# Eight dense experts instead of six, packed in columns of 256, with two token tiles behind the routed loop and each scatter issued ahead of a gather

### Which function is being tuned?

```python
x = x + attn_a(layernorm(x)); x = x + ffn(layernorm(x))
x = x + attn_b(layernorm(x)); x = x + ffn(layernorm(x))

def ffn(x):                                        # x: 2048 x 256
    probs = softmax(x @ gate_weight.T)             # 32 experts
    topv, topi = top_k(probs, 8)
    topv = topv / topv.sum(-1)
    active = (topv * alpha >= 0.05) | fallback     # the likeliest expert, where none is left
    w = topv * active / (topv * active).sum(-1)
    combine = zeros.at[tokens, topi].add(w)
    for e in range(32):                            # INTER = 96
        g, u = split(x @ gate_up[e].T, 2)
        acc = acc + (silu(g) * u) @ down[e].T * combine[:, e]
```

### What does the change do?

Eight experts, the last eight of the 32, are dense. Their 768 hidden columns are cut in three passes of 256 instead of three of 192: the weights are laid out so that one pass has 256 gate columns and 256 up columns side by side, and the hidden columns are turned and multiplied down as two full pieces of 128 rows. As the cuts no longer fall between experts, the routing weight is applied in pieces by expert (`segments`): three, four and three a tile instead of two a pass. For the first pass, ScalarE applies it in 48 small operations, where GpSimd did it in four. The routed lists hold 24 experts instead of 28 places of which two were empty. One dense tile fewer goes beside the loop, none ahead of it, and two behind it, both at a time, with their own buffers. In GpSimd's loop each scatter is issued ahead of the gather of eight blocks later; before, it was behind it.

```diff
@@ -31,15 +31,16 @@
 J = T // P
 LOW = 64
 HIGH = T // LOW
-ND = 6
-FIRST = 4
-ES = E - FIRST
+ND = 8
+DC = 2 * P
+ES = E - ND
 PARTS = ES * HIGH // P
 BLOCKS = T * TOPK // P + ES + 16
 EBITS = (E - 1).bit_length()
 TROWS = T + P
 XC = D + E
 NACC = 2
+BEHIND = 2
 BIG = 3.0e38
 
 HEADS = 32
...
@@ -191,8 +193,8 @@
         low1h = sb("low1h", [P, 2, PARTS, LOW, 4], F16)
         pad_to_scaled = sb("pad_to_scaled", [P, 4 * NT * E - PARTS * LOW * 4])
         act = per_expert("act")
-        dense_g = sb("dense_g", [P, 2, 2, INTER])
-        dense_u = sb("dense_u", [P, 2, 2, INTER])
+        dense_g = sb("dense_g", [P, 2, DC])
+        dense_u = sb("dense_u", [P, 2, DC])
         two = sb("logit_prob", [P, 2 * NT * E])
         logit, prob = (two[:, n * NT * E:(n + 1) * NT * E].rearrange("p (t e) -> p t e", e=E) for n in range(2))
         act_bf = per_expert("act_bf", BF16, ES)
...
@@ -521,9 +524,9 @@
             return (b.word >> (EBITS * b.in_word)) & (E - 1)
 
         PX, PDG, PGU, PDY, PH = 0, 1, (2, 5), 3, 4
-        BESIDE = NT - 2
+        BESIDE = NT - BEHIND - 1
         MIN_STEPS = BESIDE + 1
-        EARLY_UNITS, BEFORE_RANKS = NT, 10
+        EARLY_UNITS, BEFORE_RANKS = NT, 8
 
         class EarlyUnit:
 
...
@@ -533,22 +536,51 @@
         class DenseTile:
 
             def __init__(self, g):
-                self.g, self.turn, self.t = g, g + 1, NT - 1 if isinstance(g, int) and g < 0 else g
+                self.g, self.t, self.ring, self.banks = g, g, 0, (PDG, PDY, PH)
 
             def pe(self, n):
-                return EARLY_UNITS + 6 * self.turn + n
+                return EARLY_UNITS + 6 * self.g + n
 
             def act(self, n):
-                return EARLY_UNITS + 5 * self.turn + n
+                return EARLY_UNITS + 5 * self.g + n
 
             def dve(self, n):
-                return 3 * self.turn + n
-
-        def in_front(beside_tiles):
+                return 3 * self.g + n
+
+        class BehindTile:
+
+            def __init__(self, j):
+                self.g, self.t, self.j, self.ring = None, NT - BEHIND + j, j, j
+                self.banks = ((PDG, PDY, PH), (PGU[0], PGU[1], PX))[j]
+
+            def nth(self, n):
+                return BEHIND * (n - 1) + self.j + 1 if n > 0 else 0
+
+            def pe(self, n):
+                return EARLY_UNITS + 6 * (NT - BEHIND) + self.nth(n)
+
+            def act(self, n):
+                return EARLY_UNITS + 5 * (NT - BEHIND) + self.nth(n)
+
+            def dve(self, n):
+                return 3 * (NT - BEHIND) + self.nth(n)
+
+        def behind(beside_tiles):
 
             for c in range(RING):
                 for f in beside_tiles.get(c, ()):
-                    f(DenseTile(-1))
+                    for j in range(BEHIND):
+                        f(BehindTile(j))
+
+        def dense_cols(p):
+
+            return slice(ES * GU + p * 2 * DC, ES * GU + (p + 1) * 2 * DC)
+
+        def segments(p):
+
+            at = range(p * DC, (p + 1) * DC)
+            cuts = [at[0]] + [n for n in at[1:] if n % INTER == 0] + [at[-1] + 1]
+            return [(a - p * DC, b - p * DC, ES + a // INTER) for a, b in zip(cuts, cuts[1:])]
 
         def pipeline(eng, steps, stages, words=False, beside_tiles={}, written_out=False):
 
...
@@ -616,7 +648,7 @@
                 if d.k >= 4:
                     eng.wait_ge(F.dense_act, d.k - 3)
                 for k in range(KC):
-                    ins = eng.matmul(ps[:, d.bank, 0:2 * GU], xnT[:, k, d.t * P:(d.t + 1) * P], wgu_sb[:, k, 0:2 * GU],
+                    ins = eng.matmul(ps[:, d.bank, :], xnT[:, k, d.t * P:(d.t + 1) * P], wgu_sb[:, k, dense_cols(0)],
                                      start=k == 0, stop=k == KC - 1)
                 ins.then_inc(F.dense_pe, 1)
 
...
@@ -666,27 +698,28 @@
                                      start=q == 0, stop=q == PARTS - 1)
             ins.then_inc(F.made, 1)
 
-            eng.wait_ge(s_wd, 16)
-            eng.wait_ge(F.dense_pool, EARLY_UNITS + NT // U)
+            eng.wait_ge(s_wd, 32)
+            eng.wait_ge(F.dense_pool, EARLY_UNITS + NT)
 
             def dense_gate_up(p):
                 def run(d):
                     wait_past(eng, F.dense_added, d.dve(-1) if p == 1 else d.dve(1))
                     for k in range(KC):
-                        ins = eng.matmul(ps[:, PDG, 0:2 * GU], xnT[:, k, d.t * P:(d.t + 1) * P],
-                                         wgu_sb[:, k, p * 2 * GU:(p + 1) * 2 * GU], start=k == 0, stop=k == KC - 1)
+                        ins = eng.matmul(ps[:, d.banks[0], :], xnT[:, k, d.t * P:(d.t + 1) * P],
+                                         wgu_sb[:, k, dense_cols(p)], start=k == 0, stop=k == KC - 1)
                     ins.then_inc(F.dense_pe, 1)
                 return run
 
             def dense_turn_h(p):
                 def run(d):
-                    turned = RING * d.g + p - 1
-                    wait_past(eng, F.hT, turned)
+                    if d.g is not None:
+                        wait_past(eng, F.hT, RING * d.g + p - 1)
                     if p > 0:
                         eng.wait_ge(F.dense_added, d.dve(p))
+                    wait_past(eng, F.dense_act, d.act((0, 2, 4)[p]) if p > 0 or d.g is None or d.g > 0 else 0)
                     for e in range(2):
-                        h = early_h[:, d.t, e * INTER:(e + 1) * INTER] if p == 0 else dense_h[:, p - 1, e, :]
-                        ins = eng.transpose(ps[0:INTER, PH, (1 + e) * P:(2 + e) * P], h, ident[:, :])
+                        h = early_h[:, d.t, e * P:(e + 1) * P] if p == 0 else dense_h[:, d.ring, p - 1, e * P:(e + 1) * P]
+                        ins = eng.transpose(ps[:, d.banks[2], (1 + e) * P:(2 + e) * P], h, ident[:, :])
                     ins.then_inc(F.dense_pe, 1)
                 return run
 
...
@@ -704,7 +737,6 @@
 
             beside_tiles = {0: (dense_gate_up(1), dense_turn_h(0)), 1: (dense_down(0), dense_gate_up(2), dense_turn_h(1)),
                             2: (dense_down(1), dense_turn_h(2)), 3: (dense_down(2),)}
-            in_front(beside_tiles)
             steps = loaded(eng, F)
 
             def turn_x(b):
...
@@ -759,9 +792,8 @@
             def early_out(d):
                 eng.wait_ge(F.dense_pe, d.k + 1)
                 wait_past(eng, F.dense_pool, d.k - 1)
-                gu = ps[:, d.bank, 0:2 * GU].rearrange("p (e g n) -> p e g n", e=2, g=2)
-                eng.activation(dense_g[:, d.ring, :, :], gu[:, :, 0, :], ACT.Silu)
-                eng.activation(dense_u[:, d.ring, :, :], gu[:, :, 1, :], ACT.Copy).then_inc(F.dense_act, 1)
+                eng.activation(dense_g[:, d.ring, :], ps[:, d.bank, 0:DC], ACT.Silu)
+                eng.activation(dense_u[:, d.ring, :], ps[:, d.bank, DC:], ACT.Copy).then_inc(F.dense_act, 1)
 
             for k in range(EARLY_UNITS):
                 early_out(EarlyUnit(k))
...
@@ -772,21 +804,25 @@
                 eng.activation(tok1h[:, n % 2, :, 0:h, :], high1h[:, n % 2, :, 0:h, :], ACT.Copy,
                                scale=cc("tok1")[:, t:t + 1])\
                    .then_inc(F.tok1h, 1)
+            eng.wait_ge(F.told, F.CW)
+            eng.wait_ge(F.dense_pool, EARLY_UNITS)
+            for t in range(NT):
+                for lo, hi, e in segments(0):
+                    ins = eng.activation(early_h[:, t, lo:hi], early_h[:, t, lo:hi], ACT.Copy, scale=cw[:, t, e:e + 1])
+                ins.then_inc(F.dense_pool, 1)
             def dense_silu(p):
                 def run(d):
                     eng.wait_ge(F.dense_pe, d.pe(2 * p - 1))
-                    gu = ps[:, PDG, 0:2 * GU].rearrange("p (e g n) -> p e g n", e=2, g=2)
-                    eng.activation(dense_s[:, :, :], gu[:, :, 0, :], ACT.Silu).then_inc(F.dense_act, 1)
+                    eng.activation(dense_s[:, d.ring, :], ps[:, d.banks[0], 0:DC], ACT.Silu).then_inc(F.dense_act, 1)
                 return run
 
             def dense_copy_h(p):
                 def run(d):
                     eng.wait_ge(F.dense_pe, d.pe((2, 4, 5)[p]))
-                    eng.activation(dense_hT[:, p, :], ps[0:INTER, PH, P:3 * P], ACT.Copy).then_inc(F.dense_act, 1)
+                    eng.activation(dense_hT[:, d.ring, p, :], ps[:, d.banks[2], P:3 * P], ACT.Copy).then_inc(F.dense_act, 1)
                 return run
 
             beside_tiles = {0: (dense_silu(1), dense_copy_h(0)), 1: (dense_silu(2), dense_copy_h(1)), 2: (dense_copy_h(2),)}
-            in_front(beside_tiles)
             steps = loaded(eng, F)
             if F.n == 0:
                 eng.wait_ge(F.made, F.PICKED)
...
@@ -865,8 +902,7 @@
             for t in range(NT):
                 d.add(eng.match_replace(out=left[:, t, :], in_to_replace=scaled8[:, t, :], in_values=prob[:, t, :], imm_value=-1.0))
             eng.wait_ge(F.dve, d.now)
-            did(eng.tensor_tensor(all_(act_bf), left[:, :, FIRST:], prob[:, :, FIRST:], ALU.not_equal))
```

(60 more changed lines are left out.)

### What did one profiled run look like?

How to read it: one execution, slowest core, us unless ns; L and a number is a source line. 1 busy time by engine, 2 the same in 40 slices (tenths; PEclk the granted TensorE clock), 3 DMA queues, 4 the chain that set the end, 5 groups by cost and what they waited for, 6 DMA issues and landing times.

```text
span 1147.7 us, 24110 instructions
## 1 busy us (share of the span) xinstructions
PE 954.5 (83%) x6668; PEld 742.0 (65%) x6669; DVE 664.1 (58%) x2556; ACT 492.5 (43%) x1237; POOL 632.1 (55%) x724
## 2 busy tenths in 40 slices
PE   5879679999998437999999999998775899999970
PEld 4667447777775326777777777776744577777740
DVE  4365963333333277888888888885469533333333
ACT  2223333333333145677667667766233133333320
POOL 1012314888888644666666666665122168888871
PEclk9987789999999658999999999999587899999985
DMA  8970002555555540000000000000520035555557
GB/s 328 289 247 23 10 22 48 88 89 88 89 88 89 69 146 1 2 2 2 2 1 3 1 2 2 2 2 2 226 77 0 23 74 89 87 89 88 88 76 234
DMA packets 56767, 82.83 MB, mean 72 GB/s; under 512 B 9472, under 2 KB 51712, under 8 KB 56064
## 3 DMA queue, kind: packets, MB, share of 16 engines
q0 software_dynamic: 25344, 36.78, 19.5%
q1 hardware_dynamic: 30608, 43.14, 11.2%
q10 hardware_dynamic: 720, 1.65, 0.4%
HBM read 48.37 MB, written 33.18 MB: 71 GB/s over the span
## 4 chain that ended last, share of the span: by engine, by line
PE 25%; DVE 15%; DMA 12%; issue 8%; POOL 1%; SPq 1%; ACT 1%; DVEq 0%; POOLq 0%; ACTq 0%
DMA acc<-yo,sidx 9%; DVE ps L1542 4%; PE ps L1367 4%; PE ps L1337 3%; PE ps L1352 3%; PE ps L1296 2%; DMA wgu_sb<-wgu 2%; DVE top L1542 2%; DVE low1h L940 1%; PE ps L1300 1%; PE ps L1311 1%; PE ps L1305 1%; PE ps L676 1%; PE ps L619 1%; PE ps L699 1%
## 5 line engine op out<-in xcount | busy, mean ns | idle before, releaser
L1542 DVE CUSTOM_DVE_ANT_0 ps<-ps,cst 128x256 f32<-128x256 f32 x512 | 205.8, 450 | 50.4 <-PE ps L1337 48.8
L1073 POOL DMA_INDIRECT acc<-yo,sidx x132 | 209.2, 1585 | 46.1 <-issue 28.8
L1633 POOL TENSOR_SCALAR_AFFINE_SELECT expd<-expd 128x512 f32<-128x512 f32 x256 | 158.4, 637 | 104.0 <-ACT expd L1485 99.7
L1063 POOL DMA_INDIRECT xg<-table,gidx x132 | 130.2, 986 | 136.4 <-DVE gidx L979 84.6
L1485 ACT ACTIVATE expd<-ps 128x512 f32<-128x512 f32 x256 | 148.0, 603 | 75.1 <-PE ps L1352 74.2
L992 DVE COPY sidx<-idx 128x1 uint32 (+1 forms) x132 | 20.2, 153 | 191.9 <-DMA acc<-yo,sidx 191.9
L724 PE MATMUL ps<-wgu_sb,xgT 128*128 x528 | 113.9, 339 | 2.4 <-issue 0.9
L699 PE MATMUL ps<-wd_sb,dense_hT 96*128 96x256 f32 x384 | 101.0, 386 | 2.8 <-ACT dense_hT L785 2.8
L676 PE MATMUL ps<-wgu_sb,xnT 128*128 128x384 f32 x256 | 98.7, 509 | 0.5 <-DVE dense_h L1000 0.4
L742 PE MATMUL ps<-wd_sb,hT 96*128 x264 | 89.1, 421 | 2.8 <-issue 0.7
L724 PEld LDWEIGHTS ps<-wgu_sb,xgT 128*128 128x128 f32 x528 | 84.6, 194 | 9.3 <-issue 8.9
(11 more groups left out here) (226 smaller groups left out, 2033.5 us busy)
## 6 DMA issues: line engine op xcount, KB each, us to landing
wgu_sb<-wgu SPq DMA_DIRECT2D x2, 6144.0 KB, 18.7
acc<-zeros SPq DMA_DIRECT2D x4, 2176.0 KB, 28.7
expd<-acc SPq DMA_DIRECT2D x8, 512.0 KB, 6.5
xnT<-acc SPq DMA_DIRECT2D x16, 256.0 KB, 6.8
wd_sb<-wd SPq DMA_DIRECT2D x1, 3072.0 KB, 33.0
xg<-table,gidx POOLq DMA_INDIRECT x132, 2.9
acc<-yo,sidx POOLq DMA_INDIRECT x132, 3.8
x_res<-x SPq DMA_DIRECT2D x4, 512.0 KB, 10.3
```

What stands on the lines that cost most here:

```text
L1063: eng.indirect_dma_start(out=xg[:, b.u, :], out_offset=None, in_=table, in_offset=bass.IndirectOffsetOnAxis(ap=gidx[:, b.u:b.u + 1], axis=0))\
L1073: eng.indirect_dma_start(out=F.accs[b.u % NACC], out_offset=bass.IndirectOffsetOnAxis(ap=sidx[:, b.u:b.u + 1], axis=0), in_=yo[:, b.u, :], ...
L1542: eng.tensor_tensor_reduce(out=scores, in0=scores, in1=cc(f"mask{at.slot}"), scale=1.0, scalar=-BIG, op0=ALU.add, op1=ALU.max, accum_out=t ...
L1633: eng.affine_select(out=e, in_=e, compare_op=ALU.is_ge, fill=0.0, base=0, pattern=[[0, 4], [-sign, P]], channel_multiplier=sign).then_inc( ...
```

### What were the times without the change?

| | before |
|---|---|
| median of 3 runs | 1145.75 us (1144.93 to 1148.97) |
| the profiled execution, its own time | 1149.76 us |
| its span in the trace | 1147.7 us |
| mean granted clock of TensorE | 0.911 |
| TensorE matmul busy | 954.5 us (83%) |
| VectorE busy | 664.1 us (58%) |
| ScalarE busy | 492.5 us (43%) |
| GpSimd busy | 632.1 us (55%) |
| gathers and scatters, both mixtures | 132 each |

### What did the forecast say?

GpSimd was taken to limit the expert loop, with TensorE taking over after the change; stages -13 and -12 us, lists -4 and dense tile -2 per stage, tiles behind +2, early units +2: -33, giving 1113 us, range 1097 to 1131.

### Faster or slower?

Run time stayed within half a per cent, down by 0.42%.

The changed kernel takes 1142.29 us (median of 13 runs, 1139.63 to 1145.76) beside 1147.67 us for the kernel before (13 runs, 1144.93 to 1150.39): ratio 0.9958, 95% interval 0.9947 to 0.9969. The prediction was 1113 us, 1097 to 1131.

A forecast was written before the change was run, and what follows sets the result against it.

The forecast's parts named there:

- one step of four blocks in each mixture: Expert loop: 24 routed experts instead of 26 give 64 and 60 blocks; -13 us in stage one, -12 in stage two.
- unchanged counts: Expert loop: counts stay 68 and 64, wider tile makes steps 13.6 us, about 1153 us in all; chance of slower 0.04.
- the order of scatter and gather: GpSimd's loop: putting the scatter first moves nothing once TensorE is the limit.
- the smaller terms: Outside the loop's steps: lists -4 us and dense tile ahead -2 per stage, tiles behind +2, early units +2.
- TensorE becomes the limit, at about 13.0 us a step instead of 12.75.: Expert loop: two gate-up passes per tile widen from 1.29 to about 1.72 us, so TensorE's step rises from 12.07.
- The lists get 4 us shorter in each mixture.: List building: six parts instead of seven shrink 16 one-hot tiles and smaller operations by a seventh, -4 us per stage.
- Without the dense tile ahead of the loop each mixture starts 2 us sooner.: Ahead of the loop: the dense tile goes; against the wait for the first gathers, -2 us per stage.
- Two tiles behind the loop hide mostly beneath the last scatters and loads, +2 us in all.: Behind the loop: two dense tiles mostly hidden by the last scatters and loads cost +2 us in all.

### Why was the prediction wrong?

The main cause of the miss: no step of the loop was saved. The prediction scaled the blocks by the number of routed experts, 24 instead of 26, and took off one step of four blocks in each mixture, 25 us of its 33. It named unchanged counts as the strongest way to the other side, but at 1153 us and with a small chance. The changed kernel ran 68 and 64 blocks, as before. Experts aren't equally full, and the change doesn't only add two to the dense ones: it takes the last eight where the kernel before took the first six. Counted from the reference's routing weights on these inputs, the first six fill 18 of 86 blocks in the first mixture and 18 of 82 in the second, the last eight 20 and 19. So the lists went from 68 and 64 blocks to 66 and 63, and the loop, which takes four blocks a step, rounds that up to 68 and 64 again. With the first eight experts dense instead, 63 and 58 blocks, the same kernel ran 64 and 60 and took 1116.56 us, ratio 0.9743 (0.9721 to 0.9764), inside the range that was forecast. The sizes of the other terms met there partly by luck: the order of scatter and gather, which the forecast put at nothing, gives about 5 us, and the smaller terms, put at 8 us together, come with the dearer steps to about nothing, as the next paragraphs show.

The main cause of the measured outcome, 5.4 us less: GpSimd's order, which the prediction called worth nothing. The kernel before with that order alone takes 1141.76 us (ratio 0.9959), and the changed kernel with the old order 1146.3 us (ratio 1.0004). The prediction's reason was that TensorE takes over as the limit of a step. In the steady loop the order does move nothing: a step takes 12.75 us in the kernel before and 12.74 with the order alone. It left out the two ends. With the gather first, the first scatter stands behind the gather of block 8, which has to wait for the hidden rows of block 4; in the changed kernel with the old order GpSimd was idle 2.33 us there. All later scatters keep that place, and nine scatters are left behind the last gather, 19.2 us in each mixture; with the scatter first, eight are left, 16.7 us in the first mixture and 17.9 in the second. From the first gather to the last scatter the new order takes 2.6 us less in each mixture, 5.3 us in both, beside 4.0 us between the medians and 5.3 us by the two ratios. The order must be kept throughout: used in the first step alone it gave nothing (ratio 1.0007), used in all steps but the first little (0.9991).

Point by point, the other steps:

- *TensorE becomes the limit, at about 13.0 us a step instead of 12.75.* Right: the wide pass takes 1.72 us instead of 1.29, as said, and steps with a dense tile 12.86 us. The price was small because TensorE had slack beside GpSimd: where the chain lay on TensorE, a step took 12.07 us before, where it lay on GpSimd's scatters 12.75. From the first to the last scatter the packing costs 2.5 us in the first mixture and 2.2 us in the second (206.7 and 194.0 us before, 209.2 and 196.2 us in the changed kernel with the old order).
- *The lists get 4 us shorter in each mixture.* Mis-sized. In the first mixture the first gather started 2.1 us sooner (162.05 us instead of 164.17). In the second the time from the landing of the expert weights to the first gather went from 65.4 us (838.58 to 904.00) to 64.2 (834.39 to 898.58). The one-hot tiles did shrink, by 2.6 us (20.8 to 18.2 us), and another list operation, which had overlapped with a GpSimd multiplication that ScalarE now does, fell from 6.36 to 2.17 us. But the early units, the 16 tiles' gate and up products of the first dense pass, stand on TensorE ahead of the products that the lists need, and in the second mixture they took 30.8 us together instead of 23.4: VectorE waited 5.79 us for these, 0.89 before (5.79 and 1.60 in the first mixture). The prediction had put only 2 us on them in all.
- *Without the dense tile ahead of the loop each mixture starts 2 us sooner.* Right in the first mixture, less in the second. Between the first gather and the first scatter, and without the new order, 26.8 us became 24.8 in the first mixture and 25.0 became 24.6 in the second.
- *Two tiles behind the loop hide mostly beneath the last scatters and loads, +2 us in all.* Right. In the changed kernel with the old order, the time from the last scatter's start to the next attention's first `q_k_lo` operation went from 31.0 to 31.9 us in the first mixture, and to the end of the span from 24.7 to 25.5 us in the second. With the new order the second has 24.6 us, but its last scatter starts 17.9 us behind the last gather, beside 16.7 in the first mixture; why is not shown.

So the packing and the moved tiles are worth nothing together, 1.0004 (0.9992 to 1.0016). In the traces of single executions, what they save ahead of the first scatter (4.6 us in the first mixture; 2.5 in the second, from the landing of the expert weights) they mostly lose in the loop (2.5 and 2.2 us) and behind it (0.9 and 0.8); and the two blocks and the one that they take off the lists are lost in rounding.

### What carries over to other kernels?

Count data-dependent work for the very items that move, and round it as the loop does, before pricing a step: a block that doesn't complete a step is worth nothing, and a choice of which items to move can be worth more than how many. Where one engine issues both the loads and the stores of a pipelined loop, their order can leave the steady state as it is (12.75 and 12.74 us a step here) and still set where the first store waits and how many stores are left when the last load has gone; price the two ends apart from the step. Work that is put into a quiet stretch still delays what stands behind it in its engine's order.

### What did the runs show of the hardware?

A small VectorE operation became six times as long beside GpSimd. The list operation `pick` (128x172, 16-bit) took 255 ns in the median and up to 1582 ns in the kernel before, where GpSimd multiplied early hidden rows at the same time, and at most 264 ns in the changed kernel (128x168), where ScalarE does that. By lines of VectorE, before and after, and GpSimd's four products beside the second mixture's `pick` operations in the kernel before, 1.45 us each:

```profile
L925 DVE TENSOR_SCALAR pick<-first_high,cst x28: 251/255/1582, 129.1 to 872.8; 128x172 f16<-128x172 f16 x28
```

```profile
L961 DVE TENSOR_SCALAR pick<-first_high,cst x24: 256/258/264, 132.2 to 870.6; 128x168 f16<-128x168 f16 x24
```

```profile
865.46 5.78 POOL L1048 TENSOR_TENSOR early_h<-early_h,cw 128x768 f32<-128x768 f32 x4
866.68 6.36 DVE L925 TENSOR_SCALAR pick<-first_high,cst 128x172 f16<-128x172 f16 x14
```

The Trainium skill, "SBUF — State Buffer", section "Who interferes with whom", says that VectorE and GpSimd share one pair of ports, and that a VectorE instruction in a two-port mode and a GpSimd instruction shut each other out for a whole instruction. The durations agree with it: the longest `pick`, 1.58 us, lasted about as long as one GpSimd product, 1.45 us. That `pick` ran in such a mode no row shows.

The other way round, in the run that moved three early units beside VectorE's list work, one of GpSimd's products took 3.38 us where others took 0.72. VectorE then ran `TENSOR_TENSOR` operations with two inputs for the one-hot tiles; that these were the cause is not shown.
